# A vision-language block on one Trainium2 core: the opening of the token blocks re-ordered, routing done for two blocks at a time, and products of the identity put in the matrix engine's waits

### What is the reference?

```python
# x: (4, 1024, 256); ctx: (4, 77, 256); 16 heads of 16; FF 1024; 7 routed experts and one shared
x = x + tanh(g_xattn) * attention(layernorm(x), ctx, ctx)         # W_q, W_k, W_v, W_o with biases
def ffn(x):
    h = (layernorm(x) * ln_g + ln_b).reshape(4096, 256)
    top_vals, top_idx = top_k(h @ Wr, 2)
    gates = softmax(top_vals)
    idx = top_idx.T.reshape(-1)                                    # all first choices, then all second
    onehot = one_hot(idx, 7)
    pos = sum(cumsum(onehot, axis=0) * onehot, axis=-1) - 1        # place in the expert's queue
    keep = pos < 732                                               # the capacity
    ye[e] = (silu(xe[e] @ W1[e]) * (xe[e] @ W3[e])) @ W2[e]        # for the tokens placed at expert e
    routed = scatter_add(ye at (idx, pos), weighted by gates * keep)
    shared = silu(h @ W1s) * (h @ W3s) @ W2s
    return routed + shared
x = x + tanh(g_ffn) * ffn(layernorm(x))
```

### Which lines change?

Five things are changed together.

- The orders of steps: `first_period` is written anew, the second block has its own `second_period` (first `up(0)`, then the transposes of the maxima; the logits of the first block come after `up(1)`), and `period` and `last_period` are altered. Steps are cut in parts that can be placed apart: `norm` in `stats_x`, `scale_x` and `residual`, `queries` in `queries` and `queries_out`, `project` in `project` and `project_out`.
- `keep_busy`, a new step of PE: float32 products of the 128x128 identity with itself, into a bank that nothing reads from then. There are 72 of them at eight places, all in `first_period`, the last 12 behind the second block's maxima.
- Routing: the first six blocks are routed as three pairs (`Group`), with `choose`, `count` and the positions done on 8 tiles at once, and `place` once for the first and once for the second choices; the last two blocks are done singly as before. The work for a pair lies in the two periods that follow it.
- Inputs are laid out on the host: the context transposed, the four attention matrices in one array, and seven small inputs in one array of 24 columns, so that each is one transfer or a part of one.
- The splits of the value and output weights move from DVE to POOL, and the POOL and ACT splits of the shared expert's weights are spread over several steps. Semaphores, banks and buffers follow.

```diff
--- before.py
+++ after.py
@@ -83,51 +85,72 @@
         return Turn(self.i, 0) if self.c == 1 else Turn(self.i - 1, 1)
+def norm(do, b):
+    do("stats_x", b)
+    do("scale_x", b)
+    do("residual", b)
 def first_period(do, b):
     n = b.next()
+    do("keep_busy", 2, 18, "ident_ready", 1)
+    do("context")
+    do("weights", 1)
     do("project_keys")
-    do("norm", b)
-    do("keys_lo")
+    do("keep_busy", 2, 4, "ident_ready", 1)
+    do("stats_x", b)
+    do("weights", 0)
+    do("scale_x", b)
+    do("bias_keys")
     do("transpose_x", b)
-    do("norm", n)
+    do("weights", 2)
+    do("keep_busy", 2, 4, "ident_ready", 1)
     do("queries", b)
-    do("project_values")
+    do("keep_busy", 3, 4, "ident_ready", 1)
+    do("queries_out", b)
     do("keys", b)
+    do("residual", b)
     do("stack", b)
-    do("maxima", b, 0)
-    do("maxima", b, 1)
+    do("shared_weights")
+    for t in range(TT):
+        do("maxima", b, t)
+        if t == 1:
+            do("keep_busy", 6, 4, "xl_ready", KD)
+        if t == 2:
+            do("project_values")
+    do("maxima_T", b)
+    do("keep_busy", 4, 8, "m_done", TT)
+    do("stack_maxima", b)
+    do("more_shared")
+    do("values_out")
+    norm(do, n)
+    do("first_scores", b)
     do("transpose_x", n)
-    do("maxima", b, 2)
-    do("maxima", b, 3)
-    do("maxima_T", b)
-    do("stack_maxima", b)
     do("route_const")
+    do("scores", b, 0)
+    do("shared_hi", 3, 5)
+    do("shared_lo", 6, 10)
     do("queries", n)
-    do("first_scores", b)
-    for half in range(2):
-        do("scores", b, half)
+    do("scores", b, 1)
+    do("queries_out", n)
     do("stack", n)
     do("maxima", n, 0)
     do("maxima", n, 1)
     do("attention_hi", b)
     do("project", b)
+    do("shared_hi", 5, 6)
+    do("shared_lo", 10, NPIECE)
+    do("project_out", b)
     do("maxima", n, 2)
-    do("maxima", n, 3)
-    do("maxima_T", n)
-    do("stack_maxima", n)
+    do("keep_busy", 3, 18, "m_done", TT + 2)
     do("norm2", b)
     do("transpose_z", b)
-    do("first_scores", n)
-    do("logits", b)
-    do("logits_T", b)
-    do("choose", b)
-    do("norm", n.next())
-def period(do, b):
+    do("maxima", n, 3)
+    do("keep_busy", 2, 12, "m_done", TT + 3)
+def second_period(do, b):
     n, f = b.next(), b.prev()
@@ -141,53 +164,133 @@
     def down(k):
         do("down", f, k)
+    up(0)
+    do("maxima_T", b)
+    do("stack_maxima", b)
+    up(1)
+    do("hidden", f, 1)
+    do("logits", f)
+    do("logits_T", f)
+    do("first_scores", b)
+    nxt("stats_x")
     nxt("keys")
-    if not b.at(1):
-        do("slots", f)
     do("scores", b, 0)
-    if b.at(1):
-        do("count", f)
-        do("counted", f)
-        do("slots", f)
+    nxt("scale_x")
+    nxt("residual")
     do("scores", b, 1)
-    up(0)
-    do("place", f)
+    up(2)
     do("attention_hi", b)
-    up(1)
     nxt("transpose_x")
-    up(2)
+    up(3)
     do("project", b)
+    do("project_out", b)
     nxt("queries")
+    nxt("queries_out")
     nxt("stack")
     do("norm2", b)
     down(0)
     down(1)
     nxt("maxima", 0)
+    up(4)
+    do("transpose_z", b)
+    down(2)
+    up(5)
+    do("logits", b)
+    down(3)
+    do("logits_T", b)
+    up(6)
+    nxt("maxima", 1)
+    down(4)
+    nxt("maxima", 2)
+    down(5)
+    nxt("maxima", 3)
+    up(7)
+    nxt("maxima_T")
+    nxt("stack_maxima")
+    down(6)
+    do("last_hidden", f)
+    nxt("first_scores")
+    do("choose", b)
+    do("stats_x", n.next())
+    down(7)
+    do("shared_out", f)
+def period(do, b):
+    n, f = b.next(), b.prev()
+    odd = b.c == 1
+    def nxt(step, *args):
+        do(step, n, *args)
+    def up(k):
+        do("up", f, k)
+    def down(k):
+        do("down", f, k)
+    nxt("keys")
+    do("scores", b, 0)
+    nxt("scale_x")
+    nxt("residual")
+    if not odd:
+        do("gate_exps", f)
+    do("scores", b, 1)
+    up(0)
+    if odd:
+        do("place", f.prev(), 1)
+    else:
+        do("count", f)
+    do("attention_hi", b)
+    if not odd:
+        do("counted", f)
+        do("positions", f)
+    up(1)
+    nxt("transpose_x")
+    up(2)
+    do("project", b)
+    do("project_out", b)
+    nxt("queries")
+    nxt("queries_out")
+    nxt("stack")
+    do("norm2", b)
+    down(0)
+    down(1)
+    if not odd:
+        do("one_hots", f, 0)
+    nxt("maxima", 0)
     up(3)
     do("transpose_z", b)
     up(4)
+    if not odd:
+        do("place", f, 0)
     down(2)
     do("logits", b)
     up(5)
     do("logits_T", b)
     down(3)
-    do("choose", b)
     nxt("maxima", 1)
     up(6)
     nxt("maxima", 2)
     down(4)
+    nxt("maxima", 3)
     down(5)
-    nxt("maxima", 3)
-    up(7)
     nxt("maxima_T")
     nxt("stack_maxima")
-    do("count", b)
+    up(7)
     down(6)
     do("last_hidden", f)
-    do("counted", b)
     nxt("first_scores")
+    if not odd:
+        do("one_hots", f, 1)
+    if odd or b.at(NB - 2):
+        do("choose", b)
     if not b.at(NB - 2):
-        do("norm", n.next())
+        do("stats_x", n.next())
     down(7)
     do("shared_out", f)
...
+class Group:
+    def __init__(self, b):
+        single = b.at(NB - 2) or b.at(NB - 1)
+        self.n = b.n - NB + 2 + NPAIRS if single else b.i
+        self.pair = not single
+        self.t0 = TT if b.at(NB - 1) else 0
+        self.nt = TT if single else TP
+        self.tiles = slice(self.t0, self.t0 + self.nt)
+        self.placed = b.n if single else b.n - 1
+    def choices(self, c):
+        return slice(c, c + 1) if self.pair else slice(0, 2)
...
@@ -301,14 +429,34 @@
     return h // 8 * P + column_tile(p, w) + place_in_tile(p) * DH
+def pv_bank(b, p):
+    return 4 + (p // 2 % 2 if b.at(0) else p // 2)
+def queries_bank(b):
+    return 6 if b.at(1) else 4
+def logits_bank(b):
+    return 6 if b.at(0) else 4
+def logits_T_bank(b):
+    return 7 if b.at(0) else 3
 def count_bank(b):
-    return 7 if b.at(0) else 4
-def place_bank(b):
-    return 5 if b.at(NB - 1) else 3
+    return 4 if b.at(NB - 2) or b.at(NB - 1) else 3
+def place_bank(b, c):
+    return 3 if c == 1 else 5
 def max_banks(b, t):
@@ -316,17 +464,22 @@
     if b.at(0):
         return (0, 1, 2) if t % 2 else (3, 4, 5)
     if b.at(1):
-        return (3, 6, 7) if t % 2 else (0, 1, 2)
+        return (3, 4, 5) if t % 2 else (0, 1, 2)
     return 3, 4, 5
 def maxT_bank(b):
-    return 0 if b.at(1) else 3
+    return 3
 def project_bank(b, t):
-    return 4 + t % 2 if b.at(0) else 3 + t % 3
+    return 6 + t // 2 if b.at(0) else 3 + t % 3
+def project_at(b, t):
+    return t % 2 * D if b.at(0) else 0
 def z_bank(b):
...
+        def load_attention(j, end, loaded):
+            sp.dma_start(watt_stage[:, j:end], a["att"][:, j:end]).then_inc(loaded, 16)
+        sp.dma_start(ctx_f.rearrange("p k b t -> p (k b t)"), a["ctx"]).then_inc(sig["ctx_loaded"], 16)
+        load_attention(1, 2, sig["wk_loaded"])
         sp.dma_start(xb[0], x_rows[0]).then_inc(x_loaded[0], 16)
-        sp.dma_start(bk[:, :], a["L0_xattn_b_k"].rearrange("(k p) -> p k", p=P), allow_slow_non_contiguous=True)\
-          .then_inc(sig["bk_loaded"], 16)
-        load_attention(0, sig["wq_loaded"])
-        const(bq[:, :], a["L0_xattn_b_q"].rearrange("(k p) -> p k", p=P), small=True)
-        const(tbo[:, :], a["L0_xattn_b_o"].partition_broadcast(P))
-        const(gx[:, :], a["g_xattn"].partition_broadcast(P))
-        const(gy[:, :], a["g_ffn"].partition_broadcast(P))
+        sp.dma_start(small[:, :], a["small"]).then_inc(sig["small_loaded"], 16)
+        load_attention(0, 1, sig["wq_loaded"])
+        load_attention(2, 4, stage_loaded[0])
+        sp.dma_start(bvb[:, :], a["L0_xattn_b_v"].partition_broadcast(SK)).then_inc(sig["consts_loaded"], 16)
+        sp.dma_start(tbo[:, :], a["L0_xattn_b_o"].partition_broadcast(P)).then_inc(sig["consts_loaded"], 16)
         sp.dma_start(xb[1], x_rows[1]).then_inc(x_loaded[1], 16)
-        const(bvb[:, :], a["L0_xattn_b_v"].partition_broadcast(SK))
-        const(wrf[:, :, :], a["L0_ffn_Wr"].rearrange("(k p) e -> p k e", p=P))
-        const(lng[:, :], a["L0_ffn_ln_g"].rearrange("(k p) -> p k", p=P), small=True)
-        const(lnb[:, :], a["L0_ffn_ln_b"].rearrange("(k p) -> p k", p=P), small=True)
-        assert n_const == NCONST
-        load_attention(2, stage_loaded[0])
-        load_output_weights(sig["wo_loaded"])
-        def project_keys():
+        def load_shared(h):
+            if h >= 3:
+                sp.wait_ge(sig["wsplit_lo"], NSTEP0 + 2 * (h - 2))
+            if h == 5:
+                sp.wait_ge(sig["xT_ready"], 2 * KD)
+            m, part = h // 2, h % 2
+            kk = wsv[m].shape[1] // 2
+            sp.dma_start(sh_stage[h].rearrange("p (k f) -> p k f", k=kk), wsv[m][:, part * kk:(part + 1) * kk])\
+              .then_inc(shared_loaded[h % 3], 16)
+        for h in range(3):
+            load_shared(h)
...
+        def weights(first):
+            if first < 2:
+                return
+            for j in range(2, 4):
```

(165 more changed lines are left out.)

477 lines of the change are left out of this document (258 added, 219 removed).

### Where does the old version spend its time?

One profiled execution on the slowest core, in us unless ns is written; L12 is line 12 of the kernel. 1 busy time (PEld: TensorE's weight loads), 2 busy tenths in 40 slices (PEclk: granted clock), 3 DMA queues, 4 the chain that ended last, 5 costly groups with the idle time before them and its releaser, 6 DMA issues.

```text
span 908.2 us, 14547 instructions
## 1 busy us (share of the span) xinstructions
PE 826.7 (91%) x5130; PEld 713.9 (79%) x5130; DVE 609.4 (67%) x1360; ACT 385.8 (42%) x718; POOL 326.0 (36%) x259
## 2 busy tenths in 40 slices
PE   4766799998999999999899999999999999999991
PEld 3533686885866858758687789999999999999991
DVE  5566877878779778787777766566665656565340
ACT  3254235336344254263535345354444545453330
POOL 5171403104013031040112840846547281823333
PEclk9868799999999999999999999999999999999996
DMA  6542041122400423203113332334434333431111
GB/s 170 139 140 63 10 117 36 44 74 49 117 15 21 116 49 69 56 27 93 36 43 119 110 99 93 83 87 103 85 102 82 86 74 104 97 66 19 16 19 19
DMA packets 97297, 66.93 MB, mean 74 GB/s; under 512 B 57910, under 2 KB 84716, under 8 KB 97240
## 3 DMA queue, kind: packets, MB, share of 16 engines
q1 hardware_dynamic: 43624, 55.40, 21.8%
q0 software_dynamic: 53088, 10.30, 8.3%
q10 hardware_dynamic: 528, 0.52, 0.2%
HBM read 37.38 MB, written 14.27 MB: 57 GB/s over the span
## 4 chain that ended last, share of the span: by engine, by line
PE 68%; DVE 13%; issue 7%; POOL 2%; ACT 1%; DVEq 0%; DMA 0%; POOLq 0%
PE bank L1367 19%; PE bank L1369 18%; PE bank L1368 18%; PE bank L1583 2%; PE bank L1584 2%; PE bank L1585 2%; DVE hidden L1097 2%; PE bank L1448 1%; PE bank L1621 1%; DVE bn_parts L1049 1%; DVE normed_heads L1101 1%; DVE row_max L1087 1%; DVE float_data L1170 1%; PE bank L1549 1%; DVE float_data L1068 1%
## 5 line engine op out<-in xcount | busy, mean ns | idle before, releaser
L1367 PE MATMUL bank<-split_operands 128*128 128x366 f32 (+4 forms) x1148 | 385.7, 336 | 15.2 <-DVE split_operands L1017 9.7
L1368 PE MATMUL bank<-split_operands 128*128 128x366 f32 (+4 forms) x1148 | 379.4, 331 | 0.0
L1369 PE MATMUL bank<-split_operands 128*128 128x366 f32 (+4 forms) x1148 | 379.3, 330 | 0.0
L1367 PEld LDWEIGHTS bank<-split_operands 128*128 128x128 f32 (+1 forms) x1148 | 217.2, 189 | 36.9 <-DVE split_operands L1022 7.2
L1369 PEld LDWEIGHTS bank<-split_operands 128*128 128x128 f32 (+1 forms) x1148 | 216.5, 189 | 12.4
L1368 PEld LDWEIGHTS bank<-split_operands 128*128 128x128 f32 (+1 forms) x1148 | 217.5, 189 | 9.7
L836 POOL DMA_INDIRECT out<-float_data,scatter_now x42 | 125.5, 2987 | 179.6 <-issue 93.0
L1350 DVE TENSOR_TENSOR hidden<-bank,float_data 128x366 f32<-128x366 f32 x112 | 60.4, 540 | 113.9 <-PE bank L1369 113.9
L1003 ACT ACTIVATE float_data<-bank 128x366 f32<-128x366 f32 x112 | 53.5, 477 | 113.7 <-PE bank L1369 113.7
L1000 ACT CAST split_operands<-hidden 128x366 fp32r<-128x366 f32 x112 | 55.7, 497 | 68.4 <-DVE hidden L1350 67.3
L812 POOL DMA_INDIRECT float_data<-z_scratch,gather_now x42 | 72.1, 1718 | 14.9 <-issue 14.0
(11 more groups left out here) (152 smaller groups left out, 1099.9 us busy)
## 6 DMA issues: line engine op xcount, KB each, us to landing
float_data<-in_L_ffn_W SPq DMA_DIRECT2D x21, 1024.0 KB, 8.6
split_operands<-split_operands SPq DMA_DIRECT2D x96, 128.0 KB, 2.3
float_data<-in_x SPq DMA_DIRECT2D x8, 512.0 KB, 4.8
z_scratch<-float_data SPq DMA_DIRECT2D x8, 512.0 KB, 3.1
out<-float_data SPq DMA_DIRECT2D x7, 512.0 KB, 2.8
split_operands<-split_operands SPq DMA_DIRECT2D x8, 192.0 KB, 3.8
float_data<-in_L_ffn_W1s SPq DMA_DIRECT2D x2, 512.0 KB, 4.1
float_data<-in_L_ffn_W3s SPq DMA_DIRECT2D x2, 512.0 KB, 4.9
```

The source lines that it names most:

```text
L1367: pe.matmul(o, lhs[0], rhs[0], start=first, stop=False)
L1368: pe.matmul(o, lhs[0], rhs[1], start=False, stop=False)
L1369: return pe.matmul(o, lhs[1], rhs[0], start=False, stop=last)
```

### How fast was the old version?

| | |
|---|---|
| time, median of 3 | 911.22 us (911.18 to 912.15) |
| the profiled execution | 909.93 us |
| its span | 908.2 us |
| mean granted clock of PE, as a share of full speed | 0.968 |
| PE busy | 826.7 us (91%) |
| DVE busy | 609.4 us (67%) |
| ACT busy | 385.8 us (42%) |
| POOL busy | 326.0 us (36%) |

### What was predicted before the run?

PE was taken to bound the kernel, with the gain in its opening: routing wait 5, maxima and first waits 7, smaller waits 2, clock 7, less 2 for identity products, about 19 us; forecast 892 us, range 883 to 903.

### Did it help?

Run time went down by 1.7%.

| | before | changed |
|---|---|---|
| time, median | 911.68 us (911.18 to 913.73, 4 runs) | 895.66 us (895.07 to 899.88, 4 runs) |
| profiled execution | 909.93 us | 895.07 us |
| its span | 908.2 us | 893.3 us |
| mean granted clock | 0.968 | 0.982 |
| PE busy | 826.7 us | 832.9 us |

The ratio is 0.9826, 95% interval 0.9807 to 0.9846: 1.7% faster, 16.0 us. Measured once more, the same kernel took 894.75 us (893.43 to 896.65, 5 runs) beside 911.79 us for the kernel before, ratio 0.9817 (0.98 to 0.9834).

A forecast was written before the change was run, and what follows sets the result against it.

The forecast's parts named there:

- PE bounds the kernel, so the gain lies before the first `up`: Whole kernel: PE nearly always busy after the opening, so savings lie before 97.6 us, where it idles 38.4 us.
- The clock gives back 7 of 9 us: Opening, four 10 us stretches at low granted clock: full clock would return some 9 us, of which 7 were counted.
- The waits give 14 us: PE's waits before the first `up`: routing 5 us, half the maxima's and first waits 7, smaller waits between 2.
- The first wait: PE's wait at the kernel's start: about half would go, 3.6 us, counted within the 7 us shared with the maxima.
- The routing wait: PE's 5.1 us wait for the first block's routing on DVE, before the second block's attention: gone, 5 us gained.
- Identity products outlast their waits: Opening: identity products run on after the wait they fill has ended, costing 2 us against the gain.
- In the steady periods the routing in pairs is worth about nothing: After the opening: no wait for routing stands on PE there, so two-block routing gains about nothing.
- The strongest way to the other side: Six periods: DVE's `choose` and one-hot products delay `shared_out`, PE waits 4 us each, wins halve: some 925 us; slower 0.07.

### Why was the prediction right, and where it missed?

The time was forecast at 892 us, between 883 and 903, and the changed kernel took 895.7 us, from 911.7. **The main cause is that the matrix engine's real work in the opening now runs at full clock.** Up to the second block's logits (127.8 us before, 112.5 us after, and for equal work a gain of some 16.5 us) the engine was busy for 29.3 us at half clock before and is for 4.0 us now; the time in which it does no real product is 38.4 and 37 us, nearly the same. Without the 72 products of the identity the kernel took 904.2 us (900.5 to 907.4), and in its profile the mean granted clock of the first 97.6 us fell from 0.97 to 0.75: they are about half of the gain. What makes up the other half, of the new order, the layout of the inputs and the moved splits, was not taken apart: 12.5 of the 15.3 us by which the second block's logits come earlier are won ahead of the first block's second transposes, and there only the products were tried.

- *PE bounds the kernel, so the gain lies before the first `up`.* Right in the main: some 16.5 us of it, with 2.5 from the steady periods and nothing from the routed experts. A loss of 5.7 us further on was not foreseen.
- *The clock gives back 7 of 9 us.* Right in mechanism; the size was too small. The 9 us came from four stretches of 10 us, and the trace has 29.3 us of busy PE at half clock up to the second block's logits, worth 14.6 us, against 4.0 us after, worth 2.0. Taking out the identity products alone cost 8.6 us by the medians, and between 5 and 12 us by single runs. The Trainium skill, "TensorE: Matmul & The Clock Gate", section "HAM oscillation — how this bites in real kernels", tells of waits for data that send the engine back to half clock, over and over. The runs agree: 0.75 against 0.97.
- *The waits give 14 us, of them 5 for the routing and 7 for half of the maxima's and half of the first one.* The named waits went in part: the 5.1 us for the routing are gone, and those for the maxima fell by 5.9 us (7.6 to 1.7 us), where half would have been 3.8. But others grew, that for the stacked queries' transfer from 1.2 to 4.9 us, and identity products now fill what is left, so that the time without real products fell by only about 1 us. The sum had the shares of waits and clock nearly the wrong way round, and that its total came near is in part luck.
- *The first wait, in that sum 3.6 us.* This step failed: the first real product begins at 9.2 us instead of 7.2, and at 7.5 us with the identity products taken out. The new input layout did not start PE sooner, though the first transposes come 1.4 us earlier.
- *The routing wait, 5 us.* With a like load of small DVE operations put back, the kernel took 900.9 us, 5.3 more. But one profile of that run shows only 1.6 us for the load itself, beside a clock of 0.50 for 17 us; how much of the 5.3 us is DVE's and how much the clock's stays open. With `up(0)` and `up(1)` alone put back behind the second block's scores it took 903.4 us; of the 7.3 us that its profile lost there, 2.1 are waits and 5.2 again a low clock of 17 us, which one profile does not tie to the order.
- *Identity products outlast their waits, 2 us against.* They outlast the first one, by 1.7 us, and it cost 0.1 us at the next step; eight more of them later on left the stretch at 50.3 us to a tenth. At the two places measured the term was nearly zero.
- *In the steady periods the routing in pairs is worth about nothing.* It was 2.5 us over five periods: 1.8 us less idle time and 0.8 us less work. The periods now take 57 us and 60 to 62 us by turns, against 59.5 before. What of it is the pairs' and what the other shifts of order was not tried.
- *The strongest way to the other side: the matrix engine waits 4 us for `shared_out` in each of six periods.* It did not come: from the second block's logits to the end of the token blocks it waited 0.8 us in all for that step.
- *The largest cost is one that the sum did not have*: the period ahead of the last block's logits grew from 56.4 to 62.1 us. The prediction had looked for trouble from the long choosing on DVE, but through the wrong buffer: what happened was that ACT stood behind the gate exponential until choosing was done, and PE behind ACT. With that exponential moved behind the scores the period took 58.2 us, and with it in place but no low clock 59.4: so 1.2 us are its place, 2.7 a low clock, and 1.8 remain, in which the pair's second placing (0.97 us) now stands. Whether the exponential brings the low clock on is not shown, as three profiles with it in its place had none. In the spans the forecast of 19 us and the measured 14.9 differ by this: 15.3 us up to the second block's logits, 5.3 up to the seventh's, 5.7 against in the last period.

What stays open: why the same program's clock falls to 0.50 in one execution and not in another. From the first block's second transposes to the second block's logits the changed kernel took 50.3 us without it in both of its profiles and, with only a step some 310 us later moved, 55.5 us with it.

### What carries over to other kernels?

Where the engine that bounds a kernel has waits in its opening, count two costs, the idle time and the half clock behind it: here 38 us, and some 15 us (29.3 us of busy time at half clock). Products that nobody reads, put into such waits on a free bank, gave back 8.6 us (5 to 12 by single runs) and delayed the next real step by 0.1 us where that was measured. Shares that are worked out from waits and from clock apart mislead, since waits that go at one place came back at others here (38.4 to 37 us), while the same products ran faster. When routing work is gathered for several blocks, look at every in-order queue that holds one of its small steps: a four-column exponential on ScalarE, waiting for a longer choosing, held the score exponentials behind it; the period was 1.2 us longer with it and, in the profiles where the clock fell as well, 3.9. And one profile does not settle a difference of 5 us in such a kernel: the same opening ran with and without a low clock of that price.

### What did the runs show of the hardware?

- Nine executions of one program spread over 6.5 us (893.4 to 899.9 us), and the mean granted clock goes roughly with the time: 0.984 at 893.5 us, 0.978 at 896.2, 0.973 at 899.9. All nineteen executions of the kernel before lie between 910.6 and 913.7 us.
- One fall of the granted clock to 0.50 for about 17 us in the opening cost 5.2 us (50.3 to 55.5 us for the same work).
- In the last period PE was busy for 3.72 of 5 us and its clock fell to 0.50; in another run it was busy for 3.71 of 5 us at the same place in the program and stayed at 1.00. Low activity of the same size does not always bring the low clock.
- From 70 to 80 us PE was busy for 7.78 us in the changed kernel, whose clock then stayed at 1.00, and for 8.02 us in the run with the gate exponential moved, whose clock fell to 0.50 for 17 us behind it.
- The twelve products on the context start 0.26 us apart when PE has done nothing before them, and 0.14 us apart behind 18 products of the identity; the row of 0 to 10 us gives the clock as 1.00 in both profiles. In the first microseconds a row's clock does not tell the speed here.
